# Attention with the scores made twice: in rows for the maximum, in columns for the probabilities

## The chip, the cores and the metric

One core of one Trainium2 chip runs the whole program. The metric is the device time of one execution in microseconds, the median of several runs. The inputs are in HBM when the clock starts, and the output must be in HBM when it stops.

## What is computed

The input is `x` (16 batches, 512 tokens, 384 features) and `adj` (16 x 512 x 512), which is added to the attention scores. The layer is a graph transformer layer with 8 heads of 48 features, cut here to what matters:

```python
q, k, v = split_heads(x @ wq + bq), split_heads(x @ wk + bk), split_heads(x @ wv + bv)
scores = einsum('bhqd,bhkd->bhqk', q, k) * 48 ** -0.5 + adj[:, None, :, :]
attn = softmax(scores, axis=-1)
ctx = einsum('bhij,bhjd->bhid', attn, v)          # 8 heads side by side again
x1 = rmsnorm(x + ctx @ wo + bo, alpha1, gamma1)
x2 = rmsnorm(x1 + silu(x1 @ w1 + b1) @ w2 + b2, alpha2, gamma2)
out = layernorm(x + x2)
```

## The kernel before

**Stages.** There are two phases. The attention phase walks over the 16 batches (batch 0 and the last one, 15, are written out, batches 1 to 14 are one loop on each engine, unrolled at its end on some) and stores each head's context to a DRAM tensor. The feed-forward phase then walks over the 16 batches again. The last attention batch also does the output projection of batch 0 and the splitting of `w1`, so that the second phase can start at once.

**Precision.** Matmuls run on a rounded 4-byte type (fp32r). To keep more digits, an operand is split in `hi` (the rounded value, written by ScalarE or GpSimd) and `lo` (the rest, a subtraction on VectorE or GpSimd), and a product is made of three matmuls: hi*hi, hi*lo, lo*hi.

**One head of one batch.** `scores` (L1368 and L1375): for each of 4 tiles of 128 queries, one matmul with 128 contraction rows (the 48 rows of q hi, again the 48 of q hi, and 32 of q lo, against k hi, k lo and k hi), then one matmul with the 16 rows that are left; the four small ones run side by side in different row groups of the array. `logits` (L1090, VectorE) adds `adj` (loaded twice each batch, `adj_s` for heads 1 to 7 and `adj_first` for head 0 of the next batch), writes the negated sum to `probs` and the negated maximum of each row to `neg_max`. `exponent` (L839, ScalarE) takes the exponential with `neg_max` as its bias. `transpose_probs` (L1383, TensorE) transposes the four 128x128 blocks of a tile to `ps_t`. `pT_high` (L846, ScalarE) and `pT_low` (L1097, VectorE) split them. `attend` (L1396) multiplies with the values: 8 matmuls of 512 columns a head.

**Around it.** `project` (L1340) makes q and k of the next batch, 6 tiles of 9 matmuls of 512 columns; `project_v` 4 tiles of 9 matmuls of 384 columns. `stack_projection` on SyncE moves their rows by DMA to the stacks `q_wide`, `k_wide` and `tails`, and `copy_tails` on GpSimd (L694, L698, L704) makes seven copies a head for the small matmuls. `xT_split_both` on GpSimd (L684, L676) splits the next input. Contexts leave PSUM by `stage_context` (L243).

**Order.** Each engine has a list of its work written out by hand, with semaphores between the engines; an engine does nothing out of its list's order. SyncE issues all DMAs in one list, and a DMA whose wait is not met holds back those behind it. Two PSUM banks (`ps_g`) are shared in turn by projections, values and `attend`, four hold scores, two hold transposes.

## Time and profile before

| | us |
|---|---|
| median of 3 runs | 1906.2 (1905.65 to 1906.47) |
| span of the profiled execution | 1904.6 |
| TensorE busy in it | 1882.6 (99%), granted clock 0.999 |
| VectorE busy | 1331.1 (70%) |
| ScalarE busy | 1144.8 (60%) |
| GpSimd busy | 1134.4 (60%) |
| first matmul of the feed-forward phase | 988.46 |

The profile gives for its execution the span from the first to the last instruction; the runs' median is 1.6 us above it. A line of a timeline says when an instruction began, how long it took, its engine, its line in the kernel, what it wrote and read, and how many of them are merged. The duration of a matmul holds its latency, so the time that a matmul takes from the engine is the distance between the starts of two of them. PE is TensorE, PEld its weight loads, DVE VectorE, ACT ScalarE, POOL GpSimd, SP SyncE.

### The profile page before, as it was taken

To read this page: it belongs to the slowest core of one execution; us is meant where nothing else is said; L and a number is where in the kernel's file an instruction comes from. 1 tells how busy PE (TensorE), PEld (TensorE's weight loads), DVE (VectorE), ACT (ScalarE), POOL (GpSimd) and SP (SyncE) were. 2 spreads that over 40 slices of the span, in tenths; PEclk is the share of its full clock that TensorE was granted. 3 is DMA by queue.
4 is the path that set the end of the run, shared out by engine and by line. 5 is a ranking of instruction groups with operands and counts; after the bars stand their busy time and mean duration, and the time that the engine had idled before them with its cause. 6 is when DMAs were issued, how large, how long until landed. Compare 5 with 4: busy or idle time off the path is not lost. (4 is left out here: it accounts for less than half of the span.)

```text
span 1904.6 us, 39547 instructions
## 1 busy us (share of the span) xinstructions
PE 1882.6 (99%) x10336; PEld 1601.8 (84%) x10336; DVE 1331.1 (70%) x2583; ACT 1144.8 (60%) x2059; POOL 1134.4 (60%) x1735
## 2 busy tenths in 40 slices
PE   7999999999999999999999999999999999999998
PEld 6777787777777777777779999999999999999997
DVE  6777777777777777777887565665565665566644
ACT  5777777777777777877784444433444433444432
POOL 4655544655446554556687766676766667656653
PEclk9999999999999999999999999999999999999999
DMA  5545554455454554565552222211222211222101
GB/s 163 155 132 158 151 148 132 136 152 156 131 150 134 151 158 125 146 176 154 153 157 93 89 88 88 86 51 43 84 88 88 86 45 49 84 88 88 40 19 42
DMA packets 118474, 212.26 MB, mean 111 GB/s; under 512 B 19488, under 2 KB 48672, under 8 KB 116512
## 3 DMA queue, kind: packets, MB, share of 16 engines
q1 hardware_dynamic: 118432, 211.77, 36.9%
q8 instruction: 18, 0.29, 0.1%
q14 instruction: 24, 0.20, 0.0%
HBM read 106.83 MB, written 41.94 MB: 78 GB/s over the span
## 5 line engine op out<-in xcount | busy, mean ns | idle before, releaser
L1097 DVE TENSOR_TENSOR pT_lo<-ps_t,pT_hi 128x512 fp32r<-128x512 f32 x512 | 349.2, 688 | 96.0 <-ACT pT_hi L846 94.6
L846 ACT ACTIVATE pT_hi<-ps_t 128x512 fp32r<-128x512 f32 x512 | 303.5, 596 | 140.5 <-PE ps_t L1383 136.5
L839 ACT ACTIVATE probs<-probs,neg_max 128x512 f32<-128x512 f32 x512 | 357.6, 721 | 33.0 <-DVE neg_max L1090 32.0
L1383 PE MATMUL ps_t<-ident,probs 128*128 128x128 f32 x2048 | 311.1, 276 | 5.7 <-DVE pT_lo L1097 3.6
L1383 PEld LDWEIGHTS ps_t<-ident,probs 128*128 128x128 f32 x2048 | 241.8, 140 | 89.2 <-issue 30.8
L1090 DVE CUSTOM_DVE_ANT_0 probs<-ps_s,adj_s 128x512 f32<-128x512 f32 x424 | 278.9, 684 | 53.2 <-PE ps_s L1375 24.3
L1908 DVE TENSOR_TENSOR h_lo<-hidden,h_hi 128x512 fp32r<-128x512 f32 x192 | 168.4, 879 | 163.8 <-ACT h_hi L1812 163.6
L698 POOL CAST tails<-k_wide 16x512 fp32r<-16x512 f32 x384 | 234.9, 612 | 50.5
L2017 PE MATMUL ps_y<-w_hi,h_hi 128*128 128x384 f32 x768 | 257.9, 336 | 0.0
L2017 PE MATMUL ps_y<-w_hi,h_lo 128*128 128x384 f32 x768 | 256.8, 334 | 0.0
L2017 PE MATMUL ps_y<-w_lo,h_hi 128*128 128x384 f32 x768 | 256.8, 334 | 0.0
L694 POOL CAST k_wide<-k_wide 32x512 fp32r<-32x512 f32 x128 | 78.5, 613 | 289.4 <-DMA k_wide<-weights_hi 271.1
L1973 PE MATMUL ps_h<-in_hi,weights_hi 128*128 128x512 f32 x576 | 225.3, 391 | 0.3 <-PEq L366 0.3
L1973 PE MATMUL ps_h<-in_hi,weights_lo 128*128 128x512 f32 x576 | 224.9, 391 | 0.0
L1973 PE MATMUL ps_h<-in_lo,weights_hi 128*128 128x512 f32 x576 | 224.0, 389 | 0.0
L1396 PE MATMUL ps_g<-pT_hi,v_s 128*112 128x512 f32 x512 | 221.5, 433 | 0.1
L1804 ACT ACTIVATE hidden<-ps_h,b_c 128x512 f32<-128x512 f32 x192 | 131.9, 687 | 135.7 <-PE ps_h L1973 135.4
L1790 ACT ACTIVATE squares<-y 128x384 bf16<-128x384 f32 x64 | 33.6, 525 | 289.0 <-DVE y L1855 289.0
L1396 PE MATMUL ps_g<-pT_lo,v_s 128*112 128x512 f32 x512 | 201.6, 394 | 0.0
L1368 PE MATMUL ps_s<-k_wide,q_wide 128*128 128x512 f32 x512 | 150.2, 414 | 0.8 <-DVE neg_max L1090 0.8
L704 POOL CAST q_tails<-tails 16x128 fp32r<-16x128 f32 x384 | 111.3, 290 | 56.8 <-DMA q_wide<-wo_hi 4.4
L2017 PEld LDWEIGHTS ps_y<-w_lo,h_hi 128*128 128x128 f32 x768 | 144.2, 188 | 0.0
(120 smaller groups left out, 4012.4 us busy)
## 6 DMA issues: line engine op xcount, KB each, us to landing
ctx_dram<-ctx_stage SPq DMA_DIRECT2D x128, 224.0 KB
ctx_raw<-ctx_dram SPq DMA_DIRECT2D x15, 1792.0 KB, 7.4
k_wide<-weights_hi SPq DMA_DIRECT2D x188, 96.0 KB, 2.4
q_wide<-weights_lo SPq DMA_DIRECT2D x188, 96.0 KB, 2.3
adj_first<-in_adj SPq DMA_DIRECT2D x30, 512.0 KB, 6.7
adj_s<-in_adj SPq DMA_DIRECT2D x30, 512.0 KB, 6.5
rows<-in_x SPq DMA_DIRECT2D x16, 768.0 KB, 6.1
z<-in_x SPq DMA_DIRECT2D x16, 768.0 KB, 4.6
```

The lines of the kernel that those rows point to most:

```text
L698: pool.tensor_copy(tail(tails, g)[:, h, :], wide_of["k"][TAIL:DH, h, :]).then_inc(tails_copied, 1)
L839: nc.scalar.activation(probs[:, at, :], probs[:, at, :], ACT.Exp, scale=-1.0, bias=neg_max[:, at:at + 1]).then_inc(exp_done, 1)
L846: nc.scalar.activation(pT_hi[:, h % 2, qt, :, :], ps_t[qt % 2][:, :].rearrange("p (k i) -> p k i", k=TT), ACT.Copy)\
L1090: nc.vector.tensor_tensor_reduce(out=probs[:, at, :], in0=ps_s[qt][:, :], in1=rows, scale=-1.0, scalar=BIG, op0=ALU.add, op1=ALU.min, accu ...
L1097: nc.vector.tensor_tensor(pT_lo[:, h % 2, qt, :, :].rearrange("p k i -> p (k i)"), ps_t[qt % 2][:, :], pT_hi[:, h % 2, qt, :, :].rearrange ...
L1368: nc.tensor.matmul(ps_s[qt][:, :], lhsT=wide_of["q"][:, h, toks], rhs=wide_of["k"][:, h, :], start=True, stop=False)
L1383: last = nc.tensor.transpose(ps_t[qt % 2][:, kt * P:(kt + 1) * P], probs[:, ring(h, qt), kt * P:(kt + 1) * P], ident[:, :])
L1396: last = nc.tensor.matmul(out, lhsT=v_head, rhs=pT[:, :, kt, :], start=(kt == 0 and part == 0), stop=(kt == TT - 1 and part == 1))
L1804: nc.scalar.activation(hidden[:, j % BUFS, :], ps_h[j % BUFS][:, :], ACT.Silu, bias=b1_c[:, j:j + 1]).then_inc(hidden_ready, 1)
L1908: nc.vector.tensor_tensor(h_lo[:, j, :], hidden[:, j % BUFS, :], h_hi[:, j, :].bitcast(FP32), ALU.subtract).then_inc(h_lo_done, 1)
L1973: last = nc.tensor.matmul(out_ps, lhsT=lhsT, rhs=rhs, start=(n == 0), stop=(n == 3 * len(pairs) - 1))
L2017: end = nc.tensor.matmul(ps_y[t % 2][:, 0:D], lhsT=lhsT, rhs=rhs, start=(n == 0), stop=(n == 3 * JT - 1))
```

## The change

The probabilities are made in the layout that `attend` reads, keys in partitions, so nothing is transposed. The maximum of each query row is still needed before the exponential. So the scores are made twice.

- `row_scores` makes the scores with queries in partitions, one matmul of 96 contraction rows for each tile (q hi and q lo against k hi and k hi). A tile holds the queries 4p+t, so its stationary operand is read with a step of 4 elements. `row_maximum` on VectorE adds `adj` and keeps only the negated maximum; the sums go to one scratch tile, so each waits for the one before it.
- `relay_maximum` on SyncE copies the 512 maxima of a head by DMA to row 96 of `q_rows`, whose partner row in `k1_rows` is 1.
- `column_scores` makes the scores with keys in partitions, two matmuls for each tile: 97 rows (with the maximum) and 96 rows (k lo; the upper 48 rows are zero). `add_adj` on VectorE adds the transposed `adjT`, a new input of the program; `exponent` has no bias any more; `probs_high` on ScalarE and `probs_low` on GpSimd split the result in SBUF; `attend` waits for each tile by itself.
- `copy_tails` is gone, the rounding of the next input moves from GpSimd to ScalarE. SyncE's list has `relay_maximum`, five row stacks in place of six, and `adj` and `adjT` once each, in quarters.
- In the last attention batch three of the six parts of `w1` are split, in place of five; the other three are split by GpSimd at the start of the feed-forward phase.
- All lists are written anew. TensorE's is shown in part.

```diff
-WIDE = 2 * DH + 32
-STACKS = {"q": [(HIGH, 0, 0, DH), (HIGH, DH, 0, DH), (LOW, 2 * DH, 0, TAIL), (LOW, None, TAIL, DH)],
-          "k": [(HIGH, 0, 0, DH), (LOW, DH, 0, DH)]}
+PAIR = 2 * DH
+MAX_ROW = PAIR
+STACKS = {"q": [("q", HIGH, 0), ("q", LOW, DH)], "k": [("k1", HIGH, 0), ("k1", HIGH, DH), ("k2", LOW, 0)]}
...
 @block.sync
+            def relay_maximum(b, h):
+                wait_apart(sp, max_done, score_no(b, h, TT - 1), consts_loaded)
+                sp.dma_start(q_rows[MAX_ROW:MAX_ROW + 1, h, :].bitcast(FP32), neg_max[:, h % 4, :])\
+                    .then_inc(max_relayed[h % 2], DMA)
...
+                relay_maximum(b, 6)
+                stack_projection(b + 1, "k", 0, (0,))
+                load_adj(b + 1, 0)
+                load_adj(b + 1, 1)
+                stack_projection(b + 1, "k", 0, (1,))
+                load_adj(b + 1, 2)
+                load_adj(b + 1, 3)
+                relay_maximum(b, 7)
...
 @block.gpsimd
-            def copy_tails(b, h):
...
+            def probs_low(b, h, *kts):
+                for kt in kts:
+                    wait_apart(pool, p_hi_done, score_no(b, h, kt), consts_ready)
+                    wait_past(pool, pv_ready, H * b + h - 1)
+                    pool.tensor_tensor(p_lo[:, h % 2, kt, :], probs[:, h % 2, kt, :], p_hi[:, h % 2, kt, :].bitcast(FP32),
+                                       ALU.subtract).then_inc(p_lo_done, 1)
...
 @block.scalar
+            def exponent(b, h, *kts):
+                    nc.scalar.activation(probs[:, h % 2, kt, :], probs[:, h % 2, kt, :], ACT.Exp).then_inc(exp_done, 1)
+            def probs_high(b, h, *kts):
+                    act.wait_ge(exp_done, score_no(b, h, kt))
+                    nc.scalar.activation(p_hi[:, h % 2, kt, :], probs[:, h % 2, kt, :], ACT.Copy).then_inc(p_hi_done, 1)
...
 @block.vector
+            def row_maximum(b, h, *qts):
+                    wait_apart(dve, max_done, score_no(b, h, qt) - 1, consts_loaded)
+                    nc.vector.tensor_tensor_reduce(out=row_logits[:, :], in0=ps_r[qt % 2][:, :],
+                                                   in1=adj_s[:, qt, :], scale=-1.0, scalar=BIG,
+                                                   op0=ALU.add, op1=ALU.min,
+                                                   accum_out=neg_max[:, h % 4, qt:qt + 1]).then_inc(max_done, 1)
+            def add_adj(b, h, *kts):
+                    nc.vector.tensor_tensor(probs[:, h % 2, kt, :], ps_c[kt][:, :], adjT_s[:, kt, :],
+                                            ALU.add).then_inc(logits_ready, 1)
...
 @block.tensor
-            def transpose_probs(b, h, qt):
...
+            def row_scores(b, h, *qts):
+                    wait_past(pe, max_done, score_no(b, h, qt) - 2)
+                    nc.tensor.matmul(ps_r[qt % 2][:, :], lhsT=q_rows[0:PAIR, h, qt:N:TT],
+                                     rhs=k1_rows[0:PAIR, h, :], start=True, stop=True).then_inc(rows_ready, 1)
+            def column_scores(b, h, *kts):
+                    if kt == 0:
+                        pe.wait_ge(max_relayed[h % 2], DMA * (H // 2 * b + h // 2 + 1))
+                    wait_past(pe, logits_ready, score_no(b, h, kt) - TT)
+                    nc.tensor.matmul(ps_c[kt][:, :], lhsT=k1_rows[0:MAX_ROW + 1, h, toks],
+                                     rhs=q_rows[0:MAX_ROW + 1, h, :], start=True, stop=False)
+                    nc.tensor.matmul(ps_c[kt][:, :], lhsT=k2_rows[0:PAIR, h, toks],
+                                     rhs=q_rows[0:PAIR, h, :], start=False, stop=True).then_inc(columns_ready, 1)
+            def attend(b, h, *kts):
+                    pe.wait_ge(p_lo_done, score_no(b, h, kt))
...
+                projection("q1")
+                column_scores(b, 5, 3)
+                row_scores(b, 7, 3)
+                attend(b, 4, 0)
+                column_scores(b, 6, 0)
+                attend(b, 4, 1)
+                column_scores(b, 6, 1, 2)
+                attend(b, 4, 2)
+                    row_scores(b + 1, 0, 0)
+                attend(b, 4, 3)
+                column_scores(b, 6, 3)
+                projection("k1")
+                    row_scores(b + 1, 0, 1)
+                column_scores(b, 7, 0, 1, 2)
...
 feed-forward phase, GpSimd, first batch
-                    shared.divide_context(pool, 1)
-                    shared.split_w1(pool, raw, hi, lo, shared.w1_last_loaded, len(W1_ORDER) - 1)
+                    for at, i in enumerate(W1_ORDER[W1_EARLY:]):
+                        raw, _, hi, lo = shared.w1_parts[i]
+                        shared.split_w1(pool, raw, hi, lo, shared.w1_loaded[i], W1_EARLY + at)
+                    shared.divide_context(pool, 1)
```

## Rows read from the trace of the kernel before

**Rows 1.** Stretch from:to us, its length, then busy us (count) by engine, clock, DMA.
```profile
148.00:926.00 778.00, 775.56 (x4473) 609.66 (x4472) 604.29 (x1376) 605.75 (x1061) 420.89 (x809) 1.00 0.52 147
...
988.50:1904.00 915.50, 908.88 (x4752) 838.50 (x4752) 564.81 (x857) 384.22 (x727) 586.08 (x708) 1.00 0.21 72
```

**Rows 2.** Timeline of PE in the loop: start us, duration us, what, count.
```profile
440.91 0.39 PE L1340 MATMUL ps_g<-in_lo,weights_hi 128*128 128x512 f32 x1
...
442.52 0.39 PE L1340 MATMUL ps_g<-in_hi,weights_lo 128*128 128x512 f32 x1
...
443.15 0.48 PE L1396 MATMUL ps_g<-pT_hi,v_s 128*112 128x512 f32 x1
443.47 0.39 PE L1396 MATMUL ps_g<-pT_lo,v_s 128*112 128x512 f32 x1
...
445.53 0.60 PE L1383 MATMUL ps_t<-ident,probs 128*128 128x128 f32 x4
445.88 1.17 PE L1368 MATMUL ps_s<-k_wide,q_wide 128*128 128x512 f32 x4
446.99 0.49 PE L1375 MATMUL ps_s<-tails,q_tails 16*128 16x512 f32 x1
...
447.43 0.49 PE L1396 MATMUL ps_g<-pT_hi,v_s 128*112 128x512 f32 x1
...
450.43 0.34 PE L1340 MATMUL ps_g<-weights_lo,in_hi 128*128 128x384 f32 x1
...
451.65 0.34 PE L1340 MATMUL ps_g<-weights_hi,in_lo 128*128 128x384 f32 x1
```

**Rows 3.** The same view one batch later.
```profile
506.05 1.17 PE L1368 MATMUL ps_s<-k_wide,q_wide 128*128 128x512 f32 x4
```

**Rows 4.** Timeline of DVE in the loop.
```profile
501.49 0.69 DVE L1090 CUSTOM_DVE_ANT_0 probs<-ps_s,adj_first 128x512 f32<-128x512 f32 x1
502.10 0.08 DVE L1090 DVE_READ_ACCUMULATOR2_ANT neg_max<- 128x1 f32 x1
502.10 0.69 DVE L1097 TENSOR_TENSOR pT_lo<-ps_t,pT_hi 128x512 fp32r<-128x512 f32 x1
```

**Rows 5.** Timeline of ACT in the loop; then line 825: minimum, median, maximum in ns.
```profile
506.03 0.72 ACT L839 ACTIVATE probs<-probs,neg_max 128x512 f32<-128x512 f32 x1
506.64 0.60 ACT L846 ACTIVATE pT_hi<-ps_t 128x512 fp32r<-128x512 f32 x1
507.12 0.61 ACT L243 ACTIVATE ctx_stage<-ps_g 112x512 f32<-112x512 f32 x1
...
L825 ACT ACTIVATE in_hi<-rows x6: 616/630/635, 4.0 to 46.3; 128x512 fp32r<-128x512 f32 x6
```

**Rows 6.** Timeline of POOL in the first batch.
```profile
46.60 3.77 POOL L676 TENSOR_TENSOR in_lo<-rows,in_hi 128x512 fp32r<-128x512 f32 x3
```

**Rows 7.** Line 1908 in the feed-forward phase: minimum, median, maximum in ns.
```profile
L1908 DVE TENSOR_TENSOR h_lo<-hidden,h_hi x192: 678/693/1819, 992.2 to 1873.8; 128x512 fp32r<-128x512 f32 x192
```

**Rows 8.** DMA issues by line: count, KB each, median us to landing.
```profile
k_wide<-weights_hi SPq DMA_DIRECT2D x60, 32.0 KB, 3.4
```

**Rows 9.** Timeline of the weight loads in the loop.
```profile
503.30 0.18 PEld L1396 LDWEIGHTS ps_g<-pT_hi,v_s 128*112 128x112 f32 x1
503.40 0.18 PEld L1396 LDWEIGHTS ps_g<-pT_lo,v_s 128*112 128x112 f32 x1
```

**Rows 10.** Timeline of PE in the first batch, with idle time before it and what ended it.
```profile
41.65 0.66 PE L1383 MATMUL ps_t<-ident,probs 128*128 128x128 f32 x4 [1.35 <-ACT probs L839]
```

**Rows 11.** Timeline of POOL and PE in the last attention batch and behind it.
```profile
947.75 0.83 POOL L290 CAST weights_hi<-adj_first 128x768 fp32r<-128x768 f32 x1
948.66 1.85 POOL L292 TENSOR_TENSOR weights_lo<-adj_first,weights_hi 128x768 fp32r<-128x768 f32 x1
...
975.88 1.02 POOL L329 TENSOR_TENSOR rows<-rows,gamma_b 128x384 f32<-128x384 f32 x1
...
988.46 0.47 PE L1973 MATMUL ps_h<-in_hi,weights_hi 128*128 128x512 f32 x1 [0.33 <-PEq L366]
```

More of the change, by code:

```diff
@@ L72, in stacks_of @@
     for h in heads_of_tile(t):
[L73 to L81 removed]
+        for tile, src, dim, n in pieces_of_head(h):
+            if tile == t:
+                out.extend((h, name, part, row + dim, src, n) for name, part, row in STACKS[kind])
+    return out
 FIRST_COLS, REST_COLS, ALL_COLS = slice(0, P), slice(P, D), slice(0, D)
@@ L553, in batch, with context_piece @@
-            def batch(b, first=False, last=False):
+            def batch(b, first=False):
                 last_but_one = isinstance(b, int) and b == LAST - 1
                 last_but_two = isinstance(b, int) and b == LAST - 2
-                def stack_next(kind, t):
-                    if not last:
-                        stack_projection(b + 1, kind, t, b)
+                def context_piece(i):
+                    if last_but_two:
+                        if i == 0:
+                            for par in range(2):
+                                sp.wait_ge(ctx_stored[par], DMA * H // 2)
+                            sp.wait_ge(wo_split, 1)
+                        load_first_context(i)
+                load_xT(b + 1)
+                relay_maximum(b, 2)
+                stack_projection(b, "k", 2, (0,))
@@ L578, in batch @@
-                stack_projection(b, "k", 2, b - 1)
-                if last_but_two:
-                    for par in range(2):
-                        sp.wait_ge(ctx_stored[par], DMA * H // 2)
-                    sp.wait_ge(wo_split, 1)
-                    load_first_context(0)
-                if last:
-                    seam(2)
+                    shared.store_context(sp, ctx_dram, b - 1, 7)
+                stack_projection(b, "q", 2)
+                context_piece(0)
+                relay_maximum(b, 3)
@@ L667, in _ @@
             batch(LAST - 1)
-            batch(LAST, last=True)
+            last_batch()
         @block.gpsimd
@@ L763, in last_batch @@
-                copy_tails(LAST, H - 1)
-                behind_tails(LAST, H - 1)
+                probs_low(LAST, 1, 0, 1, 2, 3)
+                probs_low(LAST, 2, 0, 1, 2, 3)
+                pool.wait_ge(proj_ready, proj_no(LAST, "k", 2))
+                split_w1(2)
+                probs_low(LAST, 3, 0, 1, 2, 3)
+                pool.wait_ge(v_ready, TT * B)
+                for kind in "qk":
+                    for rest in (0, 1):
+                        wait_stacked(pool, kind, 2, rest, LAST)
@@ new lines, in batch @@
+                row_scores(b, 2, 0)
+                column_scores(b, 0, 0, 1, 2)
+                row_scores(b, 2, 1, 2)
+                projection("k2")
+                row_scores(b, 2, 3)
+                row_scores(b, 3, 0)
+                if not first:
+                    attend(b - 1, 7, 0, 1)
+                row_scores(b, 3, 1)
+                if not first:
+                    attend(b - 1, 7, 2)
+                column_scores(b, 0, 3)
+                if not first:
+                    attend(b - 1, 7, 3)
@@ new lines, in batch @@
+                column_scores(b, 5, 1)
+                attend(b, 3, 3)
+                row_scores(b, 7, 2)
+                column_scores(b, 5, 2)
+                projection("q1")
+                column_scores(b, 5, 3)
[5 more added lines that the diff above has]
+                attend(b, 4, 2)
+                if not last:
+                    row_scores(b + 1, 0, 0)
@@ new lines, in batch @@
+                attend(b, 4, 3)
+                column_scores(b, 6, 3)
+                projection("k1")
+                if not last:
+                    row_scores(b + 1, 0, 1)
+                column_scores(b, 7, 0, 1, 2)
+                if not last:
+                    row_scores(b + 1, 0, 2, 3)
+                column_scores(b, 7, 3)
+                attend(b, 5, 0, 1, 2)
+                if not last:
+                    row_scores(b + 1, 1, 0, 1)
+                attend(b, 5, 3)
+                projection("q2")
@@ L1541, in _ @@
+                attend(b, 6, 0)
+                if not last:
+                    row_scores(b + 1, 1, 2)
+                attend(b, 6, 1, 2)
+                if not last:
+                    row_scores(b + 1, 1, 3)
+                attend(b, 6, 3)
             prologue_project("k0")
```

1044 lines of the change are left out of this document (405 added, 639 removed).

## The prediction, made before the changed kernel ran

> **What bounds the kernel now.** I read the busy time by stretch first. From 148 to 926 us, the batch loop, TensorE is busy 775.6 of 778 us at granted clock 1.00 while VectorE and ScalarE are at 78% and GpSimd at 54%; from 988.5 us on, the feed-forward phase, it is busy 908.9 of 915.5 [rows 1]. So TensorE bounds both phases. Only the first, some 984 us, is touched, apart from its seam with the second. Busy time holds latency, though, so what an instruction costs must be read as the distance between starts, in TensorE's timeline [rows 2]:
>
> - 512 columns: from 440.91 to 442.52 us lie seven steps, 0.23 us each.
> - 384 columns: from 450.43 to 451.65 seven steps, 0.174 us each.
> - four transposes: 0.35 us (445.53 to 445.88), and the matmul behind such a group takes 0.32 instead of 0.23 (443.15 to 443.47), so 0.44 us for each group.
> - the scores of one head: 445.88 to 447.43 us, 1.55 us, of which 0.44 for the four small matmuls side by side.
>
> One batch is then 64 `attend` and 54 projection matmuls at 0.23 (27.1), 36 value matmuls at 0.174 (6.3), 8 heads of scores (12.4) and 32 groups of transposes (14.1): 59.9 us. The trace has 60.17 us from one batch to the next (445.88 to 506.05) [rows 2, 3]. The sum holds, and hardly any wait is hidden in it.
>
> **The change, TensorE in the loop.** It removes 12.4 and 14.1 us. It adds 32 row matmuls and 64 column matmuls of 512 columns, 96 x 0.23 = 22.1 us. What stays is 33.4. The new batch is 55.5 us, 4.7 under the 60.17 measured. Over the 14 loop batches that is 66 us.
>
> **Is another engine then too slow?** With no stall they have 55.5 us a batch.
>
> - VectorE: 32 row maxima and 32 additions instead of 32 `logits` and 32 `pT_low`. Both old ones take 0.61 us from start to start [rows 4], and the new ones have the same shape and one PSUM input, so 64 x 0.61 = 39. The other ten, at 0.75 at most, add 7. The wait of a row maximum for the one before costs only where two stand next to each other, 11 times a batch: 0.69 + 0.08 instead of 0.61, 1.8 us. Sum 48, 86%.
> - ScalarE: 32 exponentials at 0.61 (506.03 to 506.64) and 32 copies that read SBUF. The one that reads PSUM has 0.48 from start to start (506.64 to 507.12) and a duration of 0.60; the one that reads SBUF has a duration of 0.63 [rows 5], so I take 0.53. With three more such copies for the next input and the 18 stagings and splits at no more than 0.6, that is 19.5 + 17 + 1.6 + 10.8 = 49, 88%.
> - GpSimd: 32 `probs_low` and 3 `xT_low`, all of the kind of line 676, three in 3.77 us [rows 6]: 35 x 1.26 = 44 us, 79%. It loses all of `copy_tails`.
>
> So TensorE stays the bound, but the other three now stand at 79 to 88%, and each tile passes TensorE, VectorE, ScalarE twice and GpSimd before `attend`. Before, they stood at 54 to 78% and TensorE lost 0.3% [rows 1]. I take 0.7 us of stalls a batch (about 1.3%, four times as much), bounded by zero and by 4.7, where the gain is gone: +10 us.
>
> A subtraction with both inputs in SBUF, as `probs_low`, can collide with VectorE. In the feed-forward phase line 1908, which also reads SBUF twice, has median 0.69 but at most 1.82 us [rows 7]. The new VectorE instructions of the loop read one input from PSUM, as those before, which stayed at 0.69 [rows 4]. I count nothing for it.
>
> **The relay and SyncE's list.** A column score of head h needs the maximum of all four tiles. `relay_maximum` sits in SyncE's list behind stacks and loads; the last one of a batch stands behind four quarters of `adj`, whose waits (row maxima of the same head) are met just before its own. A small DMA lands in 3.4 us [rows 8]. The row scores are issued two heads ahead, mostly some 13 us. The tightest place is head 7: from `row_scores(7, 3)` to `column_scores(7, 0)` lie 8 `attend`, 8 column and 9 projection matmuls and two row scores, 27 x 0.23 = 6.2 us. Against that stand 0.4 for the matmul, about 0.8 for the maximum, 3.4 for the DMA and the quarter of `adj` ahead of it. This fits by about 1 us, and I leave its risk in the stalls. If the cover is gone each late us is paid once a batch, 14 us in all.
>
> **The stationary operand with a step of four.** No row of before has a strided weight load. The nearest are contiguous: two loads start 0.10 us apart [rows 9], so a load fits twice under a matmul of 0.23 and four times it doesn't. Bounds are nothing (up to twice 0.10) and 0.19 us a row matmul (four times, 0.42 - 0.23). I take nothing, being nearest to the row. The Trainium skill (SBUF — State Buffer, on cachelines) says that SBUF has lines of 16 bytes and that every access to a new line is penalized unless a line gets at least two hits. A step of four fp32 elements opens a new line with each element, so that rule speaks against this operand. [...]
>
> **The seams.**
> - First batch: it saves its 4.7 us too, but its chain is longer by the relay (3.4 us) while there are no values or earlier head to fill in. The old first batch already had single waits of 1.35 us [rows 10]. I take -1 (bounds -5 and +5).
> - Last batch: GpSimd has 32 x 1.26 = 40 us of `probs_low`, three `w1` parts at 0.83 + 1.85 + gaps = 2.8 (8.3), four gamma additions at 1.1 and four powers at 0.8, together 56 us, against TensorE's 49 (64 + 64 + 24 + 9 matmuls at 0.23 and 72 at 0.174). GpSimd starts some 3 us into the batch and its end leads to the transposes and the first feed-forward matmul. Old: 60 us from batch start (928.3) to 988.46 [rows 11]. New: about 61.5, so +1.5, nothing saved (bounds -4 and +5).
> - Feed-forward start: two more parts to split move `divide_context` and the additions behind it back by 5.6 us. TensorE needs the last parts only at its seventh tile, 12.4 us in, and the three take 9. I take +2 (bounds 0 and 6).
>
> **Sum.** 1904.6 - 66 + 10 - 1 + 1.5 + 2 = 1851.1 us of span, and with the 1.6 us by which the median stands over the span, 1852.7, say 1852 us.
>
> **The rivals.**
> 1. *The chain becomes the bound.* Relay, four engines in a row and GpSimd's 1.26 where VectorE had 0.61 make TensorE wait in every head. For it: 79 to 88% on three engines. Against it: each tile has its own semaphore and there are four score banks. With 0.3 us a head: 14 x 8 x 0.3 = 34 instead of the 10 counted, 1876 us. From 0.59 us a head on nothing is gained.
> 2. *Every change of row count in the array costs.* Row scores have 96 contraction rows, column scores 97 and 96, all others 128. In TensorE's new list that changes 112 times a batch. For it: behind transposes a matmul takes 0.32 instead of 0.23, and the four small matmuls of 16 rows take 0.44 where one takes 0.23 [rows 2]. Against it: `attend` has 112 columns instead of 128 and follows projections without a gap. At 0.09 each: 10.1 us a batch, against the 4.7 saved. Net +5.4 x 14 = 76, plus 2.5 at the seams: 1985 us, slower. It decides from 0.042 us a change.
> 3. *The strided weight load costs four loads.* 0.19 x 32 = 6.1 us a batch, net with the 0.7 of stalls +2.1, x 14 = 29: 1938 us, slower. For it only the step; that is the cacheline rule of the Trainium skill (SBUF — State Buffer) at a factor that no row shows.
>
> That it does not do what it says, so that transposes or copies are left, I give 0.02; the diff removes the functions.
>
> **How the numbers follow.** Forecast 0.64 (own range 1835 to 1868); rival 1 0.18, of which 0.03 ends slower; rival 2 0.08; rival 3 0.08 with smaller factors that end near no change in 0.02 of it; the rest 0.02. Faster by over 0.2% (3.8 us, about what a measurement of this kernel tells from none): 0.64 + 0.14 + 0.02 = 0.80. Within 0.2%: 0.04. Slower: 0.16. The range begins where stalls are almost nil and the first batch saves its share (1833), and ends at 0.45 us of stalls a head, 1892; it leaves out rivals 2 and 3.
>
> **What would show it.** Right: one batch of TensorE 55.5 to 56.5 us apart; matmuls of 96 and 97 rows 0.23 us apart in every order; exponential and copy starts 0.61 and 0.53 apart; GpSimd about 1.26 for each `probs_low` and the busiest of the three in the last batch. Wrong by rival 1: idle time ahead of `attend` put to GpSimd, or ahead of `column_scores` put to the relay's DMA. By rival 2: steps of 0.3 us wherever the row count changes. By rival 3: steps over 0.23 only at row scores, with weight loads over 0.19. If VectorE's additions grow beyond 0.7 us, GpSimd does collide with it.

## The result and the profile after

The changed kernel takes 2001.16 us (median of 4 runs, 1995.5 to 2006.47) against 1906.25 us before: ratio 1.0499, 95% interval 1.0478 to 1.0521. I had forecast 1852 us with a range of 1833 to 1892. It is 5% slower, and the sign was wrong.

The page of the changed kernel: busy time and share by engine, then two of the costliest groups (count, busy us, mean ns, idle time before them and what ended it).

```profile
PE 1874.3 (94%) x8800; PEld 1625.1 (82%) x8800; DVE 1344.5 (67%) x2584; ACT 1128.8 (57%) x2101; POOL 1339.2 (67%) x1310
...
L680 POOL TENSOR_TENSOR p_lo<-probs,p_hi 128x512 fp32r<-128x512 f32 x512 | 651.4, 1298 | 297.5 <-ACT p_hi L827 213.6
...
L1190 PE MATMUL ps_r<-k_rows,q_rows 96*128 96x512 f32 x512 | 203.0, 424 | 57.9 <-DMA k_rows<-weights_hi 46.6
```

The same windows as in [rows 1], of the changed kernel: the loop, the end of attention, and feed-forward.

```profile
148.00:926.00 778.00, 721.20 (x3075) 592.90 (x3074) 576.57 (x1309) 566.68 (x1047) 547.50 (x433) 0.98 0.52 141
985.00:1068.00 83.00, 65.01 (x260) 48.56 (x258) 51.78 (x104) 49.56 (x96) 63.69 (x56) 0.88 0.32 94
1100.00:1990.00 890.00, 886.46 (x4653) 819.70 (x4651) 542.32 (x836) 365.42 (x700) 567.55 (x695) 1.00 0.20 69
```

TensorE now idles 57 of 778 us in the loop, where it idled 2.4 before [rows 1], and no other engine is over 75%. By their busy shares, nothing that computes is the bound. One load stands once in every batch, that of the next input, and gives the length of a batch: first and last of 12 starts, 11 batches apart.

```profile
L482 SPq MOVE rows<-in_xT x12: 29/29/29, 103.5 to 798.6; - x12
```

A batch takes (798.6 - 103.5)/11 = 63.2 us; the same load of the kernel before starts at 99.2 and 760.7, 60.1 us a batch. In TensorE's timeline of the changed kernel one place repeats in every batch:

```profile
541.10 0.40 PE L1164 MATMUL ps_g<-in_hi,weights_lo 128*128 128x512 f32 x1
541.34 0.39 PE L1190 MATMUL ps_r<-k_rows,q_rows 96*128 96x512 f32 x1
545.38 0.62 PE L1190 MATMUL ps_r<-k_rows,q_rows 96*128 96x512 f32 x1 [3.66 <-DMA k_rows<-weights_hi]
...
547.12 0.63 PE L1217 MATMUL ps_g<-p_hi,v_s 128*112 128x512 f32 x1
547.55 0.63 PE L1217 MATMUL ps_g<-p_lo,v_s 128*112 128x512 f32 x1
547.98 0.63 PE L1200 MATMUL ps_c<-q_rows,k_rows 97*128 97x512 f32 x1
...
550.40 0.39 PE L1200 MATMUL ps_c<-q_rows,k_rows 97*128 97x512 f32 x1
550.63 0.40 PE L1202 MATMUL ps_c<-q_rows,k_rows 96*128 96x512 f32 x1
```

`row_scores(b, 3, 0)` waits 3.66 us for rows of k that a DMA brings, and from 547.12 on the next eight matmuls take 3.28 us (0.41 to 0.43 each) instead of eight times 0.23, which costs another 1.4 us. The granted clock (the third column from the end) in that stretch:

```profile
546.80:550.40 3.60, 3.60 (x10) 2.68 (x10) 2.70 (x7) 1.11 (x2) 0.00 (x0) 0.53 0.83 274
```

It fell to about half, the lower of its two levels (1.2 GHz), after TensorE had done nothing for 3.66 us; over the whole stretch from 148 to 926 us it is 0.98, before it was 1.00 [rows 1]. SyncE's timeline shows why the rows are late (a row is a group of DMA issues of one line):

```profile
523.63 0.53 SPq L512 DMA_DIRECT2D q_rows<-neg_max  x1
524.39 4.97 SPq L505 DMA_DIRECT2D q_rows<-weights_lo  x8
529.62 0.87 SPq L237 DMA_DIRECT2D ctx_dram<-ctx_stage  x1
530.72 1.81 SPq L505 DMA_DIRECT2D k_rows<-weights_hi  x3
532.71 0.52 SPq L512 DMA_DIRECT2D q_rows<-neg_max  x1
533.40 1.04 SPq L493 DMA_DIRECT2D adjT_s<-in_adjT  x2
534.70 0.88 SPq L237 DMA_DIRECT2D ctx_dram<-ctx_stage  x1
535.81 0.91 SPq L493 DMA_DIRECT2D adjT_s<-in_adjT  x2
536.91 6.25 SPq L505 DMA_DIRECT2D k_rows<-weights_hi  x9
543.33 0.52 SPq L512 DMA_DIRECT2D q_rows<-neg_max  x1
```

The projections leave k in three tiles of 128 rows. The second half of tile 1 holds the rows of heads 3 to 5, each of which goes to three places. It (nine transfers, 0.69 us of issue time each) stands behind the `adjT` loads, ends at 543.16 and lands at 545.3; TensorE wanted it at 541.7. From 523.6 to 543.9 SyncE has no gap of half a microsecond. A batch of its list is 50 stack transfers at 0.62 us or more, 8 relays at 0.53, 8 context stores at 0.9 and 9 loads at about 0.5: 47 us, with the short waits between groups 55 of the 63.2. The Trainium skill (Perfetto Trace Analysis, What "DMA-bound" means) counts an issuing queue whose track is solid DMA slices among the bounds of a kernel. This trace agrees for these 20 us of each batch, with the DMA engines themselves at 0.52 in the loop, and not for the batch as a whole.

The length of the list alone can't be the cause. The kernel before has a list of nearly the same length, here its stack transfers and then those of the changed kernel (minimum, median and maximum in ns; a few of the first batch stand under other names):

```profile
L519 SPq DMA_DIRECT2D q_wide<-weights_lo x453: 507/591/1170, 14.7 to 940.2; - x151
L519 SPq DMA_DIRECT2D k_wide<-weights_hi x312: 507/592/1616, 13.3 to 951.9; - x156
L519 SPq DMA_DIRECT2D tails<-weights_lo x125: 588/591/1098, 16.5 to 940.9; - x125
...
L505 SPq DMA_DIRECT2D k_rows<-weights_hi x468: 509/590/1756, 12.9 to 1008.1; - x156
L505 SPq DMA_DIRECT2D q_rows<-weights_lo x312: 519/592/1521, 14.9 to 1003.6; - x156
```

With those few it is 57 transfers a batch before and 50 after. At the same prices the old list is 57 x 0.62 + 8 x 0.9 + 5 x 0.5 = 45 us of a batch of 60.1, and TensorE hardly waited. New are the eight relays, each behind a wait for a maximum, and the moments at which the items are wanted.

Where the 89.1 us between the two spans went, by three marks (first and last start of that load, and the first feed-forward matmul):

| stretch | before | after | difference |
|---|---|---|---|
| start to first load | 99.2 | 103.5 | +4.3 |
| 11 batches | 661.5 | 695.1 | +33.6 |
| last load to feed-forward | 227.8 | 269.7 | +42.0 |
| feed-forward | 916.1 | 925.4 | +9.2 |

The load is issued by SyncE and not at TensorE's start of a batch, so the first and third rows are better read by TensorE's own loop. It begins at 94.5 us instead of 82.5, 12 us later. Its 14 batches end at 987.2 instead of 926.0, and the last of them, batch 14, takes 74.8 us (912.4 to 987.2), where it took 60.5. The last batch of attention, from there to the first feed-forward matmul, takes 81.1 instead of 62.5 us.

### The profile page after: what moved, and what is told of

Read it like the earlier page. It is cut to its first block and busy times, and to the rows that moved or that the text cites. A ratio compares the mean times of both kernels' runs of the same rounds, so it can differ in the third digit from the quotient of the medians.

```text
span 1993.7 us, 35755 instructions
## 1 busy us (share of the span) xinstructions
PE 1874.3 (94%) x8800; PEld 1625.1 (82%) x8800; DVE 1344.5 (67%) x2584; ACT 1128.8 (57%) x2101; POOL 1339.2 (67%) x1310
## 5 line engine op out<-in xcount | busy, mean ns | idle before, releaser
L680 POOL TENSOR_TENSOR p_lo<-probs,p_hi 128x512 fp32r<-128x512 f32 x512 | 651.4, 1298 | 297.5 <-ACT p_hi L827 213.6
L980 DVE CUSTOM_DVE_ANT_0 row_logits<-ps_r,adj_s 128x512 f32<-128x512 f32 x512 | 351.4, 686 | 189.9 <-PE ps_r L1190 169.7
L820 ACT ACTIVATE probs<-probs 128x512 f32<-128x512 f32 x512 | 314.4, 624 | 92.7 <-DVE probs L992 92.3
L992 DVE TENSOR_TENSOR probs<-ps_c,adjT_s 128x512 f32<-128x512 f32 x512 | 337.6, 683 | 35.4 <-PE ps_c L1202 19.0
L827 ACT ACTIVATE p_hi<-probs 128x512 fp32r<-128x512 f32 x512 | 300.2, 620 | 0.0
L1190 PE MATMUL ps_r<-k_rows,q_rows 96*128 96x512 f32 x512 | 203.0, 424 | 57.9 <-DMA k_rows<-weights_hi 46.6
L1217 PE MATMUL ps_g<-p_hi,v_s 128*112 128x512 f32 x512 | 215.9, 422 | 27.6 <-POOL p_lo L680 17.5
L1200 PE MATMUL ps_c<-q_rows,k_rows 97*128 97x512 f32 x512 | 208.1, 407 | 6.0 <-DMA q_rows<-neg_max 5.9
L1217 PE MATMUL ps_g<-p_lo,v_s 128*112 128x512 f32 x512 | 211.6, 413 | 0.0
L1202 PE MATMUL ps_c<-q_rows,k_rows 96*128 96x512 f32 x512 | 206.2, 403 | 0.0
L1609 ACT ACTIVATE squares<-y 128x384 bf16<-128x384 f32 x64 | 33.6, 524 | 289.0 <-DVE y L1674 289.0
```

The costliest lines, as they stand in the source:

```text
L680: pool.tensor_tensor(p_lo[:, h % 2, kt, :], probs[:, h % 2, kt, :], p_hi[:, h % 2, kt, :].bitcast(FP32), ALU.subtract).then_inc(p_lo_done, 1)
L820: nc.scalar.activation(probs[:, h % 2, kt, :], probs[:, h % 2, kt, :], ACT.Exp).then_inc(exp_done, 1)
L827: nc.scalar.activation(p_hi[:, h % 2, kt, :], probs[:, h % 2, kt, :], ACT.Copy).then_inc(p_hi_done, 1)
L980: nc.vector.tensor_tensor_reduce(out=row_logits[:, :], in0=ps_r[qt % 2][:, :], in1=adj_s[:, qt, :], scale=-1.0, scalar=BIG, op0=ALU.add, o ...
L992: nc.vector.tensor_tensor(probs[:, h % 2, kt, :], ps_c[kt][:, :], adjT_s[:, kt, :], ALU.add).then_inc(logits_ready, 1)
L1190: nc.tensor.matmul(ps_r[qt % 2][:, :], lhsT=q_rows[0:PAIR, h, qt:N:TT], rhs=k1_rows[0:PAIR, h, :], start=True, stop=True).then_inc(rows_re ...
```

## The experiments

Four questions, in the order in which they arose. A run named e1 to e18 is a kernel of its own. Lengths of a batch are from the row of the input load in each trace. All ratios are to the kernel before.

**Is it that one transfer? e1, e3, e4.** e1 and e3 are edits of the changed kernel, e4 one of e1.

```
e1  stack_projection(b + 1, "k", 1, (0,))
    relay_maximum(b + 1, 0)
+   stack_projection(b + 1, "k", 1, (1,))
    load_adjT(b + 1, 0) ... load_adjT(b + 1, 3)
-   stack_projection(b + 1, "k", 1, (1,))
e3  - lhsT=q_rows[0:PAIR, h, qt:N:TT]
    + lhsT=q_rows[0:PAIR, h, qt * P:(qt + 1) * P]
e4  (on e1) the relay's DMA and the wait for it out, 96 rows for 97
```

e1: 

> One edit: in SyncE's list for a batch, the second half of the stacking of k tile 1 stands ahead of the four adjT loads of the next batch instead of behind them; every transfer stays. Theory 1 (SyncE's list: its stacks cost 0.62 to 0.69 us of issue time each and this one is issued when the last adjT load may go): the wait of 3.66 us that row_scores(b,3,0) has once a batch goes, and the 1.3 us at the half clock behind it, so a batch takes about 58.5 instead of 63.5 us, 14 batches some 70 us, 1925 to 1940 us in all. Theory 2 (the chain of maximum, relay, column scores and the 1.3 us subtractions on GpSimd is the bound, and the stack is only the wait that shows): another wait takes its place, less than 15 us gained, 1985 to 2000 us.

Measured 2024.6 us, ratio 1.0621 [1.0603, 1.0639], 64.9 us a batch: slower than the changed kernel by 23 us. Neither theory said so. The wait for the k rows is gone; this is what TensorE and then ScalarE wait for from 160 to 900 us (us in total, times, longest):

```profile
PE ps_g L1217 <- ACT ctx_stage L232: 39.1, 24, 2.9
PE ps_r L1190 <- DVE neg_max L980: 21.2, 12, 2.2
...
ACT ctx_stage L232 <- DMA ctx_dram<-ctx_stage: 109.5, 23, 7.7
```

What stood behind the stack in SyncE's list (the `adjT` loads and the context store of head 4) is now later by the 5.6 us that the nine transfers take. There are two buffers for contexts, so ScalarE stands up to 7.7 us until a store has landed, and everything queued behind its staging stands with it. In the changed kernel ScalarE's same wait is 44.0 us in that window. So the late stack was one symptom: with this list another order made another item late.

e3: 

> The changed kernel with one edit: the row scores take 128 adjacent queries as stationary operand instead of every fourth (the maxima then belong to other queries than the ones they are used for). If the slow load of 310 instead of 190 ns is hidden behind a matmul of 0.23 us most of the time: 0 to 1 us a batch, 0 to 16 us in all, 1985 to 2001 us. If rival 3 of the prediction holds for part of the loss (each of the 32 loads a batch shows): 32 x 0.12 x 16 = 61 us, 1940 us.

Measured 1996.5 us, 1.0467 [1.0449, 1.0484], 63.3 us a batch. Weight loads of the row scores, min/median/max ns, first of the changed kernel, then of e3:

```profile
L1190 PEld LDWEIGHTS ps_r<-k_rows,q_rows x512: 307/308/335, 17.9 to 1033.0; 96*128 96x128 f32 x171
```

```profile
L1190 PEld LDWEIGHTS ps_r<-k_rows,q_rows x512: 186/188/334, 18.1 to 1037.6; 96*128 96x128 f32 x171
```

The step of four makes a load 308 instead of 188 ns and costs the loop nothing: a batch is as long without it. The longer load agrees with the cacheline rule of the Trainium skill (SBUF — State Buffer) that the prediction draws on.

e4: 

> The kernel of the first experiment without the relay: the negative maxima are made, but not sent to row 96, and the column scores contract over 96 rows and wait for no relay (the maximum is left out of the logits). Theory 1: relays take 8 x 0.53 = 4.2 us of SyncE a batch and its list no longer waits for the maxima; the loop gains 0 to 1.5 us a batch over the first experiment, 0 to 25 us. Theory 2 (the chain through the maximum is the bound): column scores can start some 3 us a head earlier, a batch loses all that is above the matmul stream's 55.5 us, 3 us or more a batch over the first experiment, over 45 us.

Measured 2011.1 us, 1.0558 [1.0540, 1.0577], 64.1 us a batch: 14 us under e1. TensorE's wait for the relay is not the bound; the chain behind it would have given over 45. The expectation says that SyncE no longer waits for the maxima, but the edit takes out the transfer alone and leaves that wait in the list, so no run prices these waits.

**Fewer transfers, or another order? e2, e5 to e8, e18.** The contraction of the scores can run in any order of rows. If dimension p has rows 2p and 2p+1, one transfer brings both parts of a piece:

```
- STACKS = {"q": [("q", HIGH, 0), ("q", LOW, DH)],
-           "k": [("k1", HIGH, 0), ("k1", HIGH, DH), ("k2", LOW, 0)]}
+ STACKS = {"q": [("q", (HIGH, LOW))], "k": [("k1", (HIGH, HIGH)), ("k2", (LOW, LOW))]}
```

with k's part read twice by a step of zero. That is 30 stack transfers a batch; with k1 and k2 side by side in one tile (`[P, H, 2, N]`) it is 20. The other edit, of e7 and e8 (the stores get four semaphores as well):

```
- self.ctx_stage = sb("ctx_stage", [P, 2, N])
+ self.ctx_stage = sb("ctx_stage", [P, 4, N])
- out=row_logits[:, :]
+ out=ps_r[qt % 2][:, :]
```

e2: 

> The stack of the first experiment moved, and the contraction rows interleaved (rows 2p and 2p+1 belong to dimension p), so that one transfer brings both parts of a piece: 30 stack transfers a batch instead of 50 (k2's other rows hold the low part once more instead of zeros). Theory 1: SyncE has 20 x 0.65 = 13 us less to issue in a batch; inside the loop only what of it still stands in a wait is gained over the first experiment (0 to 2 us a batch), and the first batch's waits for stacks (1.1, 2.6 and 6.0 us) shrink by half: 5 to 30 us under the first experiment. Theory 2: as the first experiment, within 5 us.

e5: 

> The interleaved contraction rows alone, with SyncE's list in the order of the changed kernel: 30 stack transfers a batch instead of 50. The first two experiments leave two readings. Order (SyncE's list is in order, and which item is late is decided by its place): here neither the second half of k tile 1 (6 transfers instead of 9) nor the context store of head 4 is pushed back, so the wait of 3.7 us shrinks by the 2 to 3 us that SyncE saves and no wait for a context store grows; the batch takes 60 to 61 us, 1950 to 1965 us in all. A bound elsewhere (ScalarE, VectorE, GpSimd or the relay): the gain stays what the second experiment had over the first, about 36 us, or less, so 1965 us or more.

e6: 

> As the one before, and k1 and k2 in one tile, so that one transfer brings both halves of a k piece to both: 20 stack transfers a batch instead of 50. If SyncE's list is what holds the batch: no wait for a stack is left, 58 to 59 us a batch, 1925 to 1945 us in all. If something else does: within 10 us of the run before.

e7: 

> As the one before, with four buffers for staged contexts instead of two, so that ScalarE never waits for a context store to land (the row maximum's elementwise output goes back to its own PSUM bank to make room). If late stores hold ScalarE and through it the banks: what is left of the waits for ctx_stage goes, 57 to 58 us a batch, 1915 to 1930 us. If SyncE was no bound any more in the run before: within 5 us of it, or slower if the PSUM output costs VectorE time (686 ns before).

e8: 

> The kernel of the first experiment (50 transfers, k tile 1's second half ahead of the adjT loads) with four context buffers. There ScalarE waited 109 us of 740 for context stores that SyncE issued late, and the matmuls 39 us for the staging behind it. If only the order in SyncE's list matters, both shown waits are now gone and the batch takes 58 to 59 us: 1930 to 1945 us. If the sum of SyncE's issue times is the bound (50 stacks x 0.62 + 8 relays x 0.53 + 8 context stores x 0.9 + 9 loads x 0.5 = 47 us and the short waits between them, 55 us of a batch of 63.5 without the long waits), the wait moves to yet another of its transfers: 60 us or more a batch, 1960 to 1990 us.

e18 (the last run made, told here because it belongs here): 

> The changed kernel with one edit: the second half of the stack of k tile 1 directly behind its first half, ahead of the relay of the next batch's head 0 and of the adjT loads, with all 50 transfers a batch. The 12 transfers take some 7.9 us of issue time from where the k tile is ready (530.7 us in the profile of the changed kernel), so the relay comes near 539 and the adjT loads near 540 instead of 533.4 us: ScalarE and VectorE wait for the context stores and adjT as in the first experiment, 64 to 65 us a batch, 2010 to 2030 us. If the order were all, 59 to 60 us a batch as in e9, 1945 to 1960 us.

| run | transfers, place of k tile 1's second half | us | ratio | batch |
|---|---|---|---|---|
| changed | 50, behind adjT | 2001.2 | 1.0499 [1.0478, 1.0521] | 63.2 |
| e1 | 50, ahead of adjT | 2024.6 | 1.0621 [1.0603, 1.0639] | 64.9 |
| e8 | as e1, 4 context buffers | 1986.6 | 1.0423 [1.0406, 1.0441] | 62.2 |
| e18 | 50, ahead of relay and adjT | 2007.8 | 1.0528 [1.0511, 1.0546] | 64.0 |
| e2 | 30, ahead of adjT | 1988.8 | 1.0426 [1.0408, 1.0443] | 62.8 |
| e5 | 30, behind adjT | 1982.9 | 1.0408 [1.0390, 1.0427] | 62.0 |
| e6 | 20, behind adjT | 1994.4 | 1.0474 [1.0457, 1.0491] | 62.8 |
| e7 | as e6, 4 context buffers | 2001.2 | 1.0503 [1.0485, 1.0520] | 63.2 |

Most of these runs miss what the expectations put on SyncE's list. e5 gains 18 us, less than its interval for an order that decides, and lies where its other reading put it (1965 us or more). e6 and e7 lie 49 and 71 us above their first intervals. e2 is 36 us under e1, where 5 to 30 were expected; only e8 lies in the interval for a bound by the sum. So cutting the issue time alone gives 18 us, and cutting it further gives nothing. (Why e7 is 7 us over e6 stays open: its row maximum takes 695 instead of 687 ns, which is no more than 4 us.) Moving the stack alone costs 23 us in e1; the 7 us of e18 are hardly told from none, as its interval overlaps that of the changed kernel. What fewer transfers run into, SyncE's timeline of e6 shows:

```profile
526.14 0.65 SPq L508 DMA_DIRECT2D k_rows<-weights_hi  x1
529.49 0.54 SPq L514 DMA_DIRECT2D q_rows<-neg_max  x1
530.19 1.05 SPq L492 DMA_DIRECT2D adjT_s<-in_adjT  x2
531.49 0.89 SPq L237 DMA_DIRECT2D ctx_dram<-ctx_stage  x1
532.63 0.92 SPq L492 DMA_DIRECT2D adjT_s<-in_adjT  x2
533.74 3.48 SPq L508 DMA_DIRECT2D k_rows<-weights_hi  x3
```

Now SyncE has time, and spends it waiting: 2.7 us at 526.8 for the maxima that the relay of the next head 0 carries, with the stack, whose data have been ready since 526.1, behind that wait. Then the stack goes out behind 1 MB of `adjT`: its three transfers take 3.48 us to issue where the one at 526.14 took 0.65, and TensorE's wait for them ends at 542.69, 5.5 us after the last was issued. The list is in order, so a wait in it delays all that follows, and transfers behind a burst also move late. e18's miss is small (2.2 us under its interval of 2010 to 2030): it was the relay that came late there, 42.1 us of waits at the column scores from 160 to 900 us.

**Both together, or the burst away: e9, e10, e11.** The second half of k tile 1 goes where SyncE had been idle:

```
-               stack_projection(b + 1, "k", 1, (0,))
+               stack_projection(b + 1, "k", 1)
                relay_maximum(b + 1, 0)
                load_adjT(b + 1, 0) ... load_adjT(b + 1, 3)
-               stack_projection(b + 1, "k", 1, (1,))
```

e9 (30 transfers): 

> Interleaved rows (30 stack transfers), and both halves of the stacking of k tile 1 in one place, ahead of the relay of the next batch's head 0 (so ahead of the wait for its maximum and of the four adjT loads). Theory 1b (what the earlier runs leave: between two batches SyncE's list has to bring k tile 1 and the four adjT tiles in about 8 us, and what stands last is late; batches took 62.0 to 64.9 us in every order tried, against 63.2 of the changed kernel): SyncE idles here some 2.5 us before that relay, so the stack costs the adjT loads only 1 to 2 us and none is late by more than 1 us; 59 to 60 us a batch, 1945 to 1960 us in all. Rival (a limit outside the list: GpSimd's 1.3 us a tile and the chain from the maximum to the exponential): a wait of another kind comes up, 61.5 us a batch or more, 1975 us or more.

Measured 1945.2 us, 1.0202 [1.0177, 1.0228], 59.3 us a batch.

e10 (20 transfers): 

> As the one before with k1 and k2 in one tile (20 stack transfers, the same bytes). If SyncE's issue time still matters: 1 to 2 us a batch less than the run before, 1925 to 1945 us. If it is the bytes of the burst (4 adjT tiles of 256 KB and 9 pieces of 96 KB): the same within 8 us.

Measured 1930.5 us, 1.0131 [1.0114, 1.0148], 58.1 us a batch.

```
e11 (on the changed kernel)
-               load_adjT(b + 1, 0) ... load_adjT(b + 1, 3)
-   wait_apart(dve, adjT_loaded[kt], DMA * (b + 1), consts_loaded)
+   wait_apart(dve, adjT_loaded[kt], DMA, consts_loaded)
```

e11: 

> The changed kernel, but adjT is loaded for batch 0 alone and used for every batch (its four loads a batch are left out, and with them the wait of SyncE's list for the last column logits). Theory 1b: the second half of k tile 1 is issued some 4 us earlier, its wait of 3.3 us a batch and the 1.3 us at the half clock go, 58.5 to 59.5 us a batch, 1925 to 1945 us in all. Rival: what is late next takes most of it back, over 61.5 us a batch, 1970 us or more.

Measured 1935.7 us, 1.0148 [1.0131, 1.0165], 58.7 us a batch. All three hold. With 50 transfers the place gains nothing (e18). With 30 it gains 38 us (e9 against e5) and with 20 it gains 64 (e10 against e6), and in both pairs the place is the only difference. e11 keeps all 50 transfers and both places and gains 65. It leaves out the four `adjT` loads, and so their place in the list, the waits for the last logits in front of them and 1 MB of traffic; which of the three counts is not told apart. Its list is still 45 us at the prices above, in a batch of 58.7. The waits at TensorE from 160 to 900 us in e10, against 40.4 us for k rows alone in the changed kernel:

```profile
PE ps_c L1201 <- DMA q_rows<-neg_max: 11.6, 11, 1.4
PE ps_g L1218 <- ACT ctx_stage L232: 0.7, 2, 0.4
PE ps_g L1218 <- POOL p_lo L681: 0.7, 1, 0.7
```

**Does GpSimd hold the loop, and what holds the ends? e12 to e15.**

```
e12 (on the changed kernel)
+   of = slice(0, N if isinstance(b, int) and b == 0 else 8)
-   pool.tensor_tensor(p_lo[:, h % 2, kt, :], ...
+   pool.tensor_tensor(p_lo[:, h % 2, kt, of], ...
```

e12: 

> The changed kernel, but from batch 1 on GpSimd makes only 8 of the 512 columns of each low half of the probabilities (the others keep old values): its 32 subtractions of 1.30 us a batch become short. Theory 1b: in the loop nothing but the last adjT loads moves (they wait for the logits, those for the low halves of two heads before), 62 to 63 us a batch; but the last batch, where GpSimd has the w1 splits, powers and gammas besides and matmuls waited for it again and again, loses some 15 to 20 us: 1970 to 1985 us in all. Rival (GpSimd bounds the loop): 58 to 60 us a batch and the last batch besides, 1920 us or less.

Measured 1980.9 us, 1.0392 [1.0375, 1.0410]. In the loop GpSimd's busy time falls to a quarter and the batch stays at 63.1 us (changed kernel: 63.2); from the last input load to the first feed-forward matmul it is 250.7 us instead of 269.7. So in the changed kernel GpSimd binds nothing in the loop and costs 19 us at the end.

e13 to e15 take GpSimd's other work out of the way, step by step on e10: gamma additions to VectorE, the first context's multiplication two heads later; then two `w1` splits into idle time; then the first batch (the constant row off VectorE, the zeroing of `k2_rows` left out, stacks ahead of the first `adjT` loads).

```
e13 -   shared.divide_context(pool, 0); shared.add_bo(pool, 0)   (batch 14)
    +   the additions after head 4, the multiplications after head 6
    +   shared.add_bo(pool, 0)          (last batch, after head 1)
    -   shared.add_gamma(pool, 0, t)
    +   shared.add_gamma(dve, 0, t)     (behind first_scale)
e14 +   split_w1(4); split_w1(W1_ORDER[3]); split_w1(W1_ORDER[4])   (end of attention)
e15 -   dve.memset(k1_rows[MAX_ROW:MAX_ROW + 1, :, :] ..., 1.0)
    +   pool.memset(k1_rows[MAX_ROW:MAX_ROW + 1, :, :] ..., 1.0)
    +   stack_projection(0, kind, t, (1,)) ahead of load_adjT(0, t) and relay_maximum(0, 1)
```

e13: 

> The kernel of run e10 with less for GpSimd in the last two batches: the four gamma additions of the first normalisation (4.6 us) go to VectorE, the multiplication of the first context by the inverse sums stands after head 6 instead of after head 4 (there it waited 5.5 us for VectorE's inverses), and the bias addition (3.9 us) stands in the last batch after head 1, where GpSimd idles. If GpSimd's list is what lengthens the end of attention: the wait of 4.1 us at the start of the last batch goes and the end comes 4 to 6 us earlier besides, 8 to 14 us in all, 1916 to 1923 us. If VectorE or ScalarE hold it: under 3 us.

Measured 1921.6 us, 1.0086 [1.0071, 1.0102]: 9 us.

e14: 

> As the one before; and two of the three late w1 splits (2.7 us each) stand at the end of attention, where GpSimd waited 5.3 us for the other engines, and the last early one behind the last low half. If the order context after splits is what makes feed-forward wait 7.3 us for its second projection: that wait is 2 us or less, and the low halves of the last heads come 2.7 us earlier; 6 to 9 us less than the run before. If it is the context's own load: no change.

Measured 1916.7 us, 1.0048 [1.0033, 1.0062]: 5 us, where 6 to 9 were expected. In TensorE's timeline the wait for the second context fell only from 7.36 to 4.00 us:

```profile
1017.27 0.69 PE L336 MATMUL ps_x<-wo_hi,ctx_hi 128*128 128x384 f32 x1 [4.00 <-DVE ctx_lo L281]
```

e15: 

> As the one before; and in the first batch: the constant row is set by GpSimd instead of by VectorE ahead of its first split, the zeroing of k2 is left out (all its rows are stacked), the second halves of the stacks of tiles 0 and 1 stand ahead of the adjT loads and of the relay of head 1. The first batch waits 7.2 instead of 5.5 us for its first matmul and 1.5, 3.9 and 3.2 us for stacks: 4 to 8 us less than the run before if these are what it loses; the kernel before the change may then be reached or passed, 1898 to 1910 us.

Measured 1910.6 us, 1.0017 [1.0003, 1.0031]: 6 us.

**What is left in the loop? e16, e17.** e10 to e15 all keep one wait a batch for the relay of head 7. In a batch of e15 the relay stands behind two quarters of `adj`:

```profile
189.88 2.17 SPq L495 DMA_DIRECT2D adj_s<-in_adj  x2
192.16 0.53 SPq L523 DMA_DIRECT2D q_rows<-neg_max  x1
```

TensorE wanted it at 196.3 and went on at 196.99. e16 puts `relay_maximum(b, 7)` ahead of `load_adj(b + 1, 2)`.

e16: 

> The kernel of run e15 with the relay of head 7 ahead of the third and fourth adj load instead of behind them. If the relay's landing is late because it queues behind 512 KB of adj: the wait of 1.0 us a batch goes, 8 to 14 us in all, 1897 to 1903 us (faster than the kernel before the change). If VectorE's maximum is what is late: no gain, and adj 1.5 us later, 1908 to 1915 us.

Measured 1904.9 us, 0.9990 [0.9981, 0.9999]. The waits at column scores for the relay, over the whole run, e15 and then e16:

```profile
  PE ps_c L1210: 13.7, 13
```

```profile
  PE ps_c L1210: 2.6, 6
```

11 us of waits go and 6 us of time, where 8 to 14 were expected. Half of it came back: from 160 to 720 us the matmuls of e16 wait 8.0 us for ScalarE's staging (1.0 in e15) and the weight loads 10.9 us for GpSimd's `p_lo` (2.3 in e15).

```
e17 (on e16)
-   CTX_AT = {6: 0, 7: 1, 8: 2}
+   CTX_AT = {5: 0, 6: 1, 7: 2}
+   shared.first_power(pool, 0, 3)   after probs_low(LAST, 6, 1), not after (LAST, 7, 0)
-   split_w1(W1_ORDER[4])            (back to feed-forward)
```

e17: 

> As the one before; and the last power of the first normalisation ahead of the low halves of heads 6 and 7 that it stood behind, one late w1 split back in feed-forward (the two phases' meeting then does not wait for GpSimd, 1.8 us), and the second context's halves made one step earlier each in feed-forward (the matmuls waited 4.0 us for them though GpSimd had divided 9 us before). 4 to 8 us less than the run before.

Measured 1900.7 us, 0.9965 [0.9951, 0.9978]: 0.35% faster than the kernel before; e16's interval only just ends below 1. Its marks, against the table above: 90.6, 640.9, 245.9 and 922.3 us. So 11 batches are now 20.6 us shorter than before and the start 8.6, but the end of attention is still 18.1 us longer and feed-forward 6.2. What holds the end there stays open.

## Why the prediction was wrong, point by point

- **What bounds the kernel before: right. The matmul stream: right in kind, 0.8 us a batch short.** In the changed kernel steps are 0.23 to 0.24 us in every order of 96, 97 and 128 rows (550.40 to 550.63 above), so rival 2 falls. In the loop of e10, e11 and e16 a batch without its long steps (all over 0.3 us counted as 0.234) is 56.3 to 56.4 us, added up from the starts of the matmuls, where the sum had 55.5: most of the new steps are 0.234 us and not 0.230. That is 11 us over 14 batches.
- **The step that failed is "The relay and SyncE's list".** I asked of this queue only whether its relays come in time. I gave its other items no time at all: neither their issue time, nor the waits ahead of them, nor the moment at which each is wanted. The price was to be read in the kernel before: its SyncE timeline has eight stacks of k in 5.19 us at 444.92. The number of transfers was no news, 57 a batch before and 50 after; laid out in order, the list would have shown nine stacks of k tile 1 behind two pairs of `adjT` loads and a wait for a maximum. What it cost: the batch was 63.2 instead of 56.2 us, 98 us over 14 batches. With fewer transfers and the other place (e10) 5.1 of these 7.0 us are gone, without the `adjT` loads (e11) 4.5; the rest is the two items above and below. e10 against e6 and e9 against e5 differ in the place alone, so the order of the list is shown as a cause; e18 shows that with 50 transfers this place doesn't help.
- **The stalls: 0.7 us a batch forecast.** Even e16 has about 1.6 in its long steps (57.95 less 56.3).
- **The tightest place, head 7: right place, wrong margin.** The forecast said "This fits by about 1 us" and "each late us is paid once a batch"; e10 to e15 are about 1 us late there, once a batch. I had taken 3.4 us for the landing. The relay of head 7 shown above was issued at 192.16 in e15, and the matmul that waited for it began 4.8 us later.
- **Other engines: right in size.** GpSimd's subtraction is 1.298 us in duration for my 1.26, and e12 shows that it does not bound the loop. VectorE's row maximum stays at 0.686 us. ScalarE is quicker than counted: back to back, its exponential takes 0.52 us for my 0.61 and its copy 0.52 for my 0.53. Rival 1, the chain, came out wrong as a mechanism (e4: 14 us for the relay; e12: nothing in the loop), and its look, idle time at `attend` put to GpSimd, is not found in the loop of the changed kernel; in e16, with the list out of the way, weight loads wait about 1 us a batch for it.
- **Strided load: right to take nothing.** 308 against 188 ns a load, and no difference in the loop (e3). Rival 3 falls.
- **First batch: forecast -1, bounds -5 and +5.** TensorE reaches its loop 12 us later than before: 1.7 us for the first matmul, held by VectorE's one-row constant ahead of its first split, and waits for stacks, some of which stand behind `adjT` loads (2.6 and 6.0 us at row scores). e15 moves both and gains 6 us on e14. So the missed term is part of it here too.
- **Last batch: forecast +1.5, bounds -4 and +5; measured +18.6 by TensorE's marks, and batch 14 ahead of it takes 11.6 us more than the 63.2 of the others, for which I had no term.** GpSimd was named as the bound there, but mis-sized: I compared sums, 56 against 49 us, and let the rest of the batch be as long as the old one. Its price over both batches is 19 us (e12), and e13, built on e10, gains 9 us by lightening them.
- **Feed-forward start: forecast +2, bounds 0 and 6; measured +9.2 over the phase.** One wait of 7.15 us is most of it. I had asked when TensorE needs the split parts and not when it needs the context divided behind them.
- **Two slips in the sums.** The lower end of the range doesn't follow from its words: without stalls and with -5 for the first batch the sum is 1839, not 1833. Four loads 0.10 us apart are 0.40, not 0.42. Neither touches the outcome.

## What to carry to other kernels

Lay out the DMA-issuing queue as an engine of its own: transfers times issue time, in order, with each wait that stands in it, against the moment at which each item is wanted. A sum that fits isn't enough: here the old list of 45 us in 60.1 held TensorE up hardly at all, and the new one of 47 in 63.2 did. With 50 transfers the two other places tried here for one stack didn't help (e1, e18), and with 20 in the old place fewer transfers didn't either (e6); both together gave 5.1 us a batch. Place each item ahead of the waits that don't concern it and ahead of bursts. A wait that you take away is worth only what the next one leaves.

## What the runs showed of the hardware

- The issue time of an SBUF to SBUF transfer hardly depended on its size here: 0.62 us for 96 KB (4.97 for eight in the changed kernel), and 0.68 in e10 for one that writes four times as much, when no burst is ahead. So merging cost nearly no issue time. Behind a burst each of the large ones took over 1 us to issue (3.48 for three in e6).
- A transfer of 2 KB lands after 1.9 us at best and 6.4 at worst in the changed kernel, depending on what was issued just before it: by medians 1.9 us for the relays of head 4 and 5.3 for those of head 2, which are issued right behind the 768 KB load of the next input.
- After an idle stretch of 3.66 us the granted clock was 0.53 for some 3.3 us of matmuls, from 1.7 us behind its end on, 0.43 us a step. The stall so cost over a third more than it shows. In e10, where no matmul waits over 1.4 us in the loop, the clock of the loop is 1.00; in e1, with more waits, it is 0.95 from 148 to 900 us.
